# Two-layer pre-norm decoder on one core: the scale of the normalisation worked out by halves, the first half at the end of the stage ahead

## The chip, the cores and the metric

One core of a Trainium2 chip runs the whole kernel. The metric is the device time of one execution in microseconds (us). The kernel before took 1617.99 us, the median of three runs (1616.47 to 1618.22).

## The reference, cut to what matters

`x` is 32 batches of 128 tokens by 128 features. Two decoder layers of three sublayers each work on it, and each sublayer takes the normalised `x` and adds its result to `x`:

```python
def _layernorm(x, axis=-1, eps=1e-05):
    m = jnp.mean(x, axis=axis, keepdims=True)
    v = jnp.var(x, axis=axis, keepdims=True)
    return (x - m) / jnp.sqrt(v + eps)

# in words, with ln = _layernorm:
x = x + attn0(ln(x))       # 16 causal heads of 8; K and V projected, gelu(o) @ Wf + bf
x = x + cross0(ln(x), ctx) # 16 heads of 8 against ctx, with a mask
x = x + ffn0(ln(x))        # up to 512, butterflies, gelu, butterflies, down to 128
x = x + rotary(ln(x))      # 16 heads of 64, rotary positions
x = x + cross1(ln(x), ctx) # 16 heads of 8 against ctx
x = x + experts(ln(x))     # a shared network and the best 2 of 8 experts
```

The normalisation has neither scale nor bias of its own. So a token needs two numbers in each sublayer, `rstd` (one over the root of its variance plus 1e-5) and `shift` (minus its mean times `rstd`).

## The kernel before, in words

**Tiles and stages.** The 128 tokens of a batch lie on the 128 partitions, so `v_x` is 128 x 32 x 128 in SBUF for the whole run, and the mean and variance of every token lie in `v_moments` (128 x 32 x 2). Work goes by pairs of batches: `B` is 32, `NP` is 16 pairs. The program is a row of stages, one after the other, each with its own block of instructions for every engine, its own semaphores, and a barrier of all engines between two of them (`phase_semaphores`; its wait is L48 in the rows):

- `setup_phase` loads `x` and small weights, takes the first moments, and splits the mask `mask_Bx1x1xS2_ff0` into parts that it stores to DRAM;
- `narrow_attention` with kind "self" (names `self_...`), then `gelu_projection` (`wf_...`), which multiplies the gelu of the stored heads by `Wf` and adds to `x`;
- `narrow_attention` with kind "cross0" (`cross_...`), `ffn_phase` (`ffn_...`), `rotary_attention` (`rot_...`), `narrow_attention` with kind "cross1" (`cross_...` again), and `experts_phase` (`ex_...`).

**The scale of the normalisation.** Six stages, all but `setup_phase` and `gelu_projection`, begin with the same work over all 32 columns. VectorE adds 1e-5 to the variances (L89, into `v_vareps`), ScalarE takes the root (L108, into `v_root`), and VectorE makes `rstd` and `shift` in six operations, each of which waits for the one ahead (L91 to L101: a reciprocal, `v_newton` in three operations that make one Newton step, `v_rstd`, `v_shift`). ScalarE's table loads are placed by the compiler ahead of the first function that needs another table. Then every stage makes the normalised tile `xn` pair by pair: L767 in the narrow stages, L1129 in `ffn_phase`, L1384 in `rotary_attention`, L118 (`apply_ln`) in `experts_phase`. Each reads column `n` of `v_rstd` and `v_shift` for batch `n`.

**Where the moments come from.** When the sublayer's result of a pair is ready, VectorE adds it to `v_x` and takes its statistics: `update_x` (L130, L134, L138) in `gelu_projection`, `ffn_phase` and `experts_phase`, `update` (L722 to L728) in the cross stages, `add_y` (L1346 to L1350) in the rotary one.

**What sets the order.** There is no scheduler: each engine carries out its instructions in the order in which its stream is written. A stage is a pipeline over steps. In the attention stages the step `t` runs over `STEPS` (`NP + 7` in the narrow ones, `NP + 4` in the rotary one) and has eight parts `u`; every piece of work stands under a condition such as `u == 1 and has(t)`, where `has(n)` says that pair `n` exists. These streams are written out in full. The other stages go through `run_steps`: four steps written out, then a hardware loop of two steps per turn, then the last steps written out.

```python
    for t in range(peel):
        step(t, t % 2, exists)
    with eng.Fori(peel // 2, NP // 2) as i:
        step(i * 2, 0, lambda n: True)
        step(i * 2 + 1, 1, lambda n: True)
```

**Other work that the prediction's steps touch.** In `setup_phase` VectorE works on the mask's parts and then adds two biases (L240), and SyncE stores the parts (L178). In the narrow stages POOL begins with a memset of `cross_vals` (L493). In cross0 ScalarE takes the exponentials of the scores (L635) and copies the high halves of ffn weights (L674), of which VectorE makes the low halves (L783); VectorE also divides the outputs by their sums (reciprocal L694, product L700). In the rotary stage VectorE turns the projections (`rot_turns`, L1374, out of the PSUM bank `rot_proj`), POOL adds the turned parts (`rot_qk`, L1253), TensorE makes the projections (L1024 to L1026), the outputs (L1452) and their mix (L1462), and ScalarE copies outputs (L1298). In `experts_phase` POOL begins with three subtractions for the low halves of weights (L1543).

## Time and profile before

| | us |
|---|---|
| median of three runs | 1617.99 (1616.47 to 1618.22) |
| the profiled execution's own time | 1618.91 |
| its span in the trace | 1617.0 |
| TensorE matmuls busy | 1372.8 (85%) |
| TensorE weight loads busy | 1097.5 (68%) |
| VectorE (DVE) busy | 1144.4 (71%) |
| ScalarE (ACT) busy | 802.1 (50%) |
| GpSimd (POOL) busy | 754.3 (47%) |

The stages begin, by the first instruction behind each barrier, at 22.5 (self), 291.5 (`gelu_projection`), 332.4 (cross0), 613.6 (`ffn_phase`), 683.5 (rotary), 1195.5 (cross1) and 1428.2 us (`experts_phase`).

How to read it: the page gives each engine's busy time over the whole span, and the stages have different limits, so a share says little about a place. The timeline lists instructions in order of time: its start, how long it took, engine, line, operation, output and inputs with their shape, and in brackets the idle time of the engine ahead of it with what ended that. "SPq", "PEq" and the like are the engines' sequencers, which issue transfers and pass semaphores. The granted clock (PEclk) is TensorE's, as a share of full speed.

### The profile page before, as it was taken

How to read it: one execution, taken by the hardware profiler on the slowest of the kernel's cores; microseconds unless marked ns; L12 is line 12 of the kernel's file. 1: busy time of each engine (PE TensorE's matmuls, PEld its weight loads, DVE VectorE, ACT ScalarE, POOL GpSimd, SP SyncE). 2: the span in 40 equal slices, each digit the busy share in tenths (PEclk: the TensorE clock that was granted, in tenths of full speed). 3: DMA queues.
4: the chain of work that ended last, by engine and by line, in shares of the span. 5: the costliest groups of instructions: out<-in, count | busy, mean ns of one | idle time of the engine just before them, and what ended most of it. 6: DMA issues, size and time to landing. Idle time of an engine off the chain costs nothing. (4 is left out here: it accounts for less than half of the span.)

```text
span 1617.0 us, 44099 instructions
## 1 busy us (share of the span) xinstructions
PE 1372.8 (85%) x15720; PEld 1097.5 (68%) x15720; DVE 1144.4 (71%) x4141; ACT 802.1 (50%) x1969; POOL 754.3 (47%) x1091
## 2 busy tenths in 40 slices
PE   1699999848999997879999999999754887868998
PEld 0477767726676666757887778777533666658898
DVE  5677776478898755568778877787445666657877
ACT  1455555624555554425555565565522666543332
POOL 3877775055444321147666766666336544230000
PEclk9999999958999998989999999999975999868999
DMA  4433331045555330000000000000004444200000
GB/s 125 116 94 92 100 91 37 1 137 174 180 159 159 105 102 1 18 22 2 2 2 2 2 2 2 2 2 2 1 20 133 132 132 127 61 1 8 14 16 16
DMA packets 80627, 96.75 MB, mean 60 GB/s; under 512 B 11374, under 2 KB 71086, under 8 KB 75058
## 3 DMA queue, kind: packets, MB, share of 16 engines
q1 hardware_dynamic: 74978, 92.10, 19.4%
q10 hardware_dynamic: 5456, 2.12, 0.5%
q8 instruction: 116, 1.90, 0.5%
q14 instruction: 77, 0.63, 0.1%
HBM read 71.68 MB, written 21.00 MB: 57 GB/s over the span
## 5 line engine op out<-in xcount | busy, mean ns | idle before, releaser
L1253 POOL TENSOR_TENSOR rot_qk<-rot_turns 128x512 f32<-128x512 f32 x128 | 164.0, 1281 | 160.7 <-DVE rot_turns L1374 157.6
L635 ACT ACTIVATE cross_expT<-cross_scoreB 128x512 f32<-128x512 f32 x256 | 150.2, 600 | 104.6 <-PE cross_scoreB L820 91.8
L1291 ACT COPY rot_pT<-rot_turn 128x512 f32<-128x512 f32 x128 | 82.1, 641 | 161.9 <-PE rot_out L1452 157.0
L751 DVE CUSTOM_DVE_ANT_0 self_seen<-self_scoreA,v_causal 128x128 bf16<-128x128 f32 x512 | 113.5, 282 | 68.8 <-PE self_scoreA L820 68.8
L1244 POOL TENSOR_TENSOR rot_probs<-rot_probs,rot_inv 128x512 f32<-128x512 f32 x128 | 133.1, 1042 | 24.4 <-DVE rot_inv L1337 22.2
L1271 ACT ACTIVATE rot_probs<-rot_score,rot_negmax 128x128 f32<-128x128 f32 x512 | 142.6, 437 | 0.0
L751 DVE CUSTOM_DVE_ANT_0 cross_seen<-cross_scoreA,cross_mask_q 128x128 bf16<-128x128 f32 x512 | 117.4, 286 | 33.3 <-PE cross_scoreA L820 33.2
L744 DVE TENSOR_REDUCE cross_negmax<-cross_scoreA 128x4 f32<-128x512 f32 x128 | 87.3, 688 | 71.2 <-PE cross_scoreA L820 69.1
L1374 DVE TENSOR_TENSOR rot_turns<-rot_proj,v_rope_cos 128x512 f32<-128x512 f32 x128 | 87.8, 686 | 55.4 <-PE rot_proj L1026 55.3
L820 PE MATMUL cross_scoreA<-cross_ks,cross_qs 125*128 125x128 bf16 x1024 | 106.3, 230 | 21.3 <-DMA cross_ks<-mask_scratch 8.4
L820 PE MATMUL cross_scoreB<-cross_qs,cross_ks 128*128 128x128 bf16 x1024 | 105.7, 228 | 17.1 <-DMA cross_qs<-cross_mT 16.1
L527 POOL TENSOR_SCALAR_AFFINE_SELECT self_expT<-self_expT 128x512 f32<-128x512 f32 x128 | 80.5, 637 | 57.8 <-ACT self_expT L635 56.0
L820 PEld LDWEIGHTS cross_scoreB<-cross_qs,cross_ks 128*128 128x128 bf16 x1024 | 65.4, 102 | 57.2 <-issue 36.4
L820 PEld LDWEIGHTS cross_scoreA<-cross_ks,cross_qs 125*128 125x128 bf16 x1024 | 78.3, 103 | 34.6 <-issue 17.5
L813 PE MATMUL cross_scoreB<-cross_mask,v_ident_r 128*128 128x512 f32 x256 | 93.3, 446 | 5.9 <-DMA cross_qs<-cross_mT 5.6
L866 PE MATMUL cross_outb<-cross_expT,cross_vals 128*32 128x128 f32 x2048 | 84.6, 284 | 14.6 <-ACT cross_oS L597 14.5
L1685 DVE SCALAR_TENSOR_TENSOR v_x<-ex_y,v_gates,v_x 128x128 f32<-128x128 f32 (+1 forms) x256 | 78.1, 347 | 18.7 <-PE ex_y L1745 8.1
L1439 PE MATMUL rot_turn<-v_ident,rot_probs 128*128 128x128 f32 x512 | 80.5, 280 | 11.8 <-ACT rot_pT L1291 10.6
L1325 DVE TENSOR_REDUCE rot_negmax<-rot_score 128x4 f32<-128x512 f32 x128 | 81.7, 680 | 10.6 <-PE rot_score L1411 10.6
L513 POOL TENSOR_SCALAR cross_mpart<-cross_negmax 128x16 bf16<-128x16 f32 x64 | 21.1, 329 | 142.5 <-DVE cross_negmax L751 87.3
L635 ACT ACTIVATE self_expT<-self_scoreB 128x512 f32<-128x512 f32 x128 | 74.6, 603 | 26.0 <-PE self_scoreB L820 25.0
L1374 DVE TENSOR_TENSOR rot_turns<-rot_proj,v_rope_sin 128x512 f32<-128x512 f32 x128 | 87.0, 680 | 0.0
(301 smaller groups left out, 3999.0 us busy)
## 6 DMA issues: line engine op xcount, KB each, us to landing
stack_scratch<-cross_part SPq DMA_DIRECT2D x32, 384.0 KB, 2.6
cross_qs<-stack_scratch SPq DMA_DIRECT2D x64, 192.0 KB
cross_ks<-stack_scratch SPq DMA_DIRECT2D x64, 192.0 KB
stack_scratch<-self_part SPq DMA_DIRECT2D x16, 384.0 KB
self_qs<-stack_scratch SPq DMA_DIRECT2D x32, 192.0 KB
self_ks<-stack_scratch SPq DMA_DIRECT2D x32, 192.0 KB
v_w_up<-in_L_ffn_up_weights SPq DMA_DIRECT2D x9, 512.0 KB, 6.5
v_w_down<-in_L_ffn_down_weights SPq DMA_DIRECT2D x9, 512.0 KB, 7.3
```

What stands on the lines that cost most here:

```text
L635: act.activation(expT[:, j % 4, :], scoreB[j % 2][:], ACT.Exp).then_inc(exp_done, 1)
L744: dve.tensor_reduce(to, scoreA[u % 2][:].rearrange("p (h k) -> p h k", h=G), AX.X, ALU.max, negate=True).then_inc(max_done, 1)
L751: dve.tensor_tensor_reduce(seen[:, (8 * k + u) % 3, i, :], scoreA[u % 2][:, i * S:(i + 1) * S], hidden, -1.0, 3e38, ALU.add, ALU.min, to[: ...
L813: pe.matmul(out[:].rearrange("p (h k) -> p h k", h=G), v["ident_r"][:], m, start=(k == 0), stop=False)
L820: mm = pe.matmul(out[:, i * S:(i + 1) * S], stationary[0:rows, n % LANES, h, b * S:(b + 1) * S], moving[0:rows, n % LANES, h, b * S:(b + 1 ...
L866: mm = pe.matmul(outb[SLOT * i:SLOT * i + SLOT, at:at + S], vals[:, n % LANES, b, head(g, i), :], expT[:, g, i * S:(i + 1) * S], start=(g ...
L1244: pool.tensor_tensor(pr, pr, inv[:, un % RING, :].unsqueeze(2).to_broadcast([P, NG, S]), ALU.mult).then_inc(normed, 1)
L1253: pool.tensor_tensor(qk[:, n % 2, u % 2, u // 2], turns[:, i % 2, 0], turns[:, i % 2, 1, ::-1, :], ALU.add).then_inc(rotated, 1)
L1271: e = act.activation(probs[:, un % RING, g * S:(g + 1) * S], scoreb[strip][:, g * S:(g + 1) * S], ACT.Exp, bias=negmax[:, un % 8, g:g + 1])
L1291: act.copy(pT[:, un % 2, :], turnb[:]).then_inc(pT_ready, 1)
L1325: dve.tensor_reduce(negmax[:, un % 8, :], scoreb[strip][:].rearrange("p (h k) -> p h k", h=NG), AX.X, ALU.max, negate=True).then_inc(max_d ...
L1374: dve.tensor_tensor(turns[:, i % 2, k].rearrange("p h (b t) -> p h b t", b=2), of, v[table][:].unsqueeze(2).to_broadcast([P, 2, 2, S]), AL ...
```

## The change

The scale is worked out by halves of 16 columns (`HALF`). The helpers `ln_var`, `ln_root` and `ln_scale` take the columns and the semaphores' counts, and replace `ln_scale_dve` and `ln_scale_act`.

- **Columns 0 to 15** are scaled at the end of the stage ahead of the one that uses them. In `gelu_projection`: variance at `t == NP - 4`, chain behind the last update. In the cross stages at `t == NP + 4`: variance at `u == 0`, root on ScalarE at `u == 1`, chain at `u == 4`. In `ffn_phase`: variance at `t == NP`, chain at `t == NP + 2`, root behind ScalarE's last step. In the rotary stage: variance at `t == NP + 1`, chain at `t == NP + 3` (`u == 3`, ahead of the last `add_y`), root behind ScalarE's last step.
- **Columns 16 to 31** are scaled in the stage itself: variance and root at its start, the chain in its third step (`t == 2`). A wait for the chain (`ln_chain`) stands ahead of the `xn` of pair 8; in the hardware loops of `ffn_phase` and `experts_phase` it stands in every step.
- **`setup_phase`** scales all 32 columns for self; self has none of this work left. In setup the variance stands ahead of the mask's parts, the chain behind them, and the root behind ScalarE's issues of DMAs.
- **`gelu_projection`**'s VectorE stream is written out in full (`peel=NP`).

In `run_steps` and the helpers:

```diff
-    with eng.Fori(peel // 2, NP // 2) as i:
-        step(i * 2, 0, lambda n: True)
-        step(i * 2 + 1, 1, lambda n: True)
+    if peel < NP:
+        with eng.Fori(peel // 2, NP // 2) as i:
+            step(i * 2, 0, lambda n: True)
+            step(i * 2 + 1, 1, lambda n: True)
...
-def ln_scale_dve(dve, v, ln):
...
+def ln_var(dve, v, var_ready, b0, b1):
+    dve.tensor_scalar(v["vareps"][:, b0:b1], v["moments"][:, b0:b1, 1], EPS, None, ALU.add).then_inc(var_ready, 1)
+
+
+def ln_root(act, v, var_ready, count, root_ready, b0, b1):
+    act.wait_ge(var_ready, count)
+    act.activation(v["root"][:, b0:b1], v["vareps"][:, b0:b1], ACT.Sqrt).then_inc(root_ready, 1)
+
+
+def ln_scale(dve, v, root_ready, count, chain, b0, b1):
+
+
+    of = lambda name: v[name][:, b0:b1]
+    dve.wait_ge(root_ready, count)
+    dve.reciprocal(of("rstd0"), of("root")).then_inc(chain, 1)
+    dve.wait_ge(chain, 1)
+    dve.tensor_tensor(of("newton"), of("rstd0"), of("rstd0"), ALU.mult).then_inc(chain, 1)
+    dve.wait_ge(chain, 2)
+    dve.tensor_tensor(of("newton"), of("newton"), of("vareps"), ALU.mult).then_inc(chain, 1)
+    dve.wait_ge(chain, 3)
+    dve.tensor_scalar(of("newton"), of("newton"), -0.5, 1.5, ALU.mult, ALU.add).then_inc(chain, 1)
+    dve.wait_ge(chain, 4)
+    dve.tensor_tensor(of("rstd"), of("rstd0"), of("newton"), ALU.mult).then_inc(chain, 1)
+    dve.wait_ge(chain, 5)
+    dve.scalar_tensor_tensor(of("shift"), v["moments"][:, b0:b1, 0], -1.0, of("rstd"), ALU.mult, ALU.mult).then_inc(chain, 1)
```

VectorE in `setup_phase`:

```diff
+            dve.wait_ge(stat_ready, 2 * B)
+            ln_var(dve, v, var_ready, 0, B)
             dve.wait_ge(row_loaded, 16)
...
             dve.tensor_copy(maskpart[:, 2, :], row[:, 2, :]).then_inc(mask_chain, 2)
+            ln_scale(dve, v, root_ready, 1, ln_chain, 0, B)
             dve.wait_ge(small_loaded, 16 * len(small))
```

`narrow_attention`, ScalarE and then VectorE:

```diff
-            ln_scale_act(act, v, ln)
+            if cross:
+                ln_root(act, v, var_ready, 1, root_ready, HALF, B)
...
+                    if u == 1 and cross and t == NP + 4:
+                        ln_root(act, v, var_ready, 2, root_ready, 0, HALF)
...
-            ln_scale_dve(dve, v, ln)
+            if cross:
+                ln_var(dve, v, var_ready, HALF, B)
...
+                    if u == 7 and cross and t == 2:
+                        ln_scale(dve, v, root_ready, 1, ln_chain, HALF, B)
+                    if u == 0 and cross and t == NP + 4:
+                        dve.wait_ge(upd, 5 * HALF // 2)
+                        ln_var(dve, v, var_ready, 0, HALF)
+                    if u == 4 and cross and t == NP + 4:
+                        ln_scale(dve, v, root_ready, 2, ln_next, 0, HALF)
+                    if u == 1 and cross and t == HALF // 2:
+                        dve.wait_ge(ln_chain, LN_OPS)
                     if u == 1 and has(t):
```

`gelu_projection`, ScalarE and then VectorE:

```diff
                                        bias=v["L0_attn_bv"][:, j:j + 1]).then_inc(g_ready, 1)
             run_steps(act, step, 0)
+            ln_root(act, v, var_ready, 1, root_ready, 0, HALF)
...
             def step(t, p, has):
+                if t == NP - 4:
+                    dve.wait_ge(upd, UPDATES * HALF // 2)
+                    ln_var(dve, v, var_ready, 0, HALF)
                 if has(t):
                     dve.wait_ge(y_ready, t + 1)
                     update_x(dve, v, t, yb[p][:, 0:W2].rearrange("p (b d) -> p b d", b=2), passed["dve"], upd)
-            run_steps(dve, step, 0)
+            run_steps(dve, step, 0, peel=NP)
+            ln_scale(dve, v, root_ready, 1, ln_next, 0, HALF)
```

`ffn_phase`, ScalarE and then VectorE:

```diff
         def _(act):
-            ln_scale_act(act, v, ln)
...
             run_steps(act, step, 1)
+            ln_root(act, v, var_ready, 2, root_ready, 0, HALF)
...
-            ln_scale_dve(dve, v, ln)
+            ln_var(dve, v, var_ready, HALF, B)
 
             dve.memset(xn[:, :, :, D - 1:D], 1.0)
 
             def step(t, p, has):
+                if isinstance(t, int) and t == NP:
+                    dve.wait_ge(upd, UPDATES * HALF // 2)
+                    ln_var(dve, v, var_ready, 0, HALF)
+                if isinstance(t, int) and t == NP + 2:
+                    ln_scale(dve, v, root_ready, 2, ln_next, 0, HALF)
                 if has(t):
                     wait(dve, xT_ready, t - 1)
+                    if not isinstance(t, int):
+                        dve.wait_ge(ln_chain, LN_OPS)
                     for b in range(2):
                         n = t * 2 + b
                         dve.tensor_scalar(xn[:, p, b:b + 1, 0:D - 1], v["x"][:, bass.ds(n, 1), 0:D - 1],
                                           v["rstd"][:, bass.ds(n, 1)], v["shift"][:, bass.ds(n, 1)],
                                           ALU.mult, ALU.add).then_inc(ln_done, 1)
+                if isinstance(t, int) and t == 2:
+                    ln_scale(dve, v, root_ready, 1, ln_chain, HALF, B)
```

`rotary_attention`, ScalarE's end and then VectorE:

```diff
                         copy_values(t - 1, u // 4 * 2 + 1)
+            ln_root(act, v, var_ready, 2, root_ready, 0, HALF)
...
-            ln_scale_dve(dve, v, ln)
+            ln_var(dve, v, var_ready, HALF, B)
 
...
+                    if u == 4 and t == 2:
+                        ln_scale(dve, v, root_ready, 1, ln_chain, HALF, B)
+                    if u == 4 and t == NP + 1:
+                        dve.wait_ge(upd, 3 * HALF)
+                        ln_var(dve, v, var_ready, 0, HALF)
+                    if u == 3 and t == NP + 3:
+                        ln_scale(dve, v, root_ready, 2, ln_next, 0, HALF)
+                    if u == 0 and t == HALF // 2:
+                        dve.wait_ge(ln_chain, LN_OPS)
```

`experts_phase`, VectorE:

```diff
         @block.vector
         def _(dve):
-            ln_scale_dve(dve, v, ln)
+            ln_var(dve, v, var_ready, HALF, B)
 
             def router(t, p, has):
                 q = 1 - p
                 if has(t):
                     wait(dve, xT_ready, t - 1)
+                    if not isinstance(t, int):
+                        dve.wait_ge(ln_chain, LN_OPS)
                     for b in range(2):
                         apply_ln(dve, v, xn[:, p, b:b + 1, :], t * 2 + b, ln_done)
+                if isinstance(t, int) and t == 2:
+                    ln_scale(dve, v, root_ready, 1, ln_chain, HALF, B)
                 n = t - 2
```

In `setup_phase` the root stands at the end of ScalarE's stream: `ln_root(act, v, var_ready, 1, root_ready, 0, B)`. In the rotary and the experts' stage ScalarE's stream begins with `ln_root(act, v, var_ready, 1, root_ready, HALF, B)`.

How instructions move, at three places. The rows show, for one engine, the number of the instruction in the engine's order, the line (of the kernel that is listed), the operation, output and inputs, and the output's size. ACT at the end of cross0, behind the last exponential, before:

```order
624 L635 ACTIVATE cross_expT<-cross_scoreB 128x512
625 L674 ACTIVATE v_wkT<-v_w_up 128x512
626 L597 COPY cross_oS<-cross_outb 128x256
627 L674 ACTIVATE v_wkT<-v_w_up 128x512
628 L674 ACTIVATE v_wvT<-v_w_down 128x512
629 L617 COPY cross_onT<-cross_endb 128x128
630 L674 ACTIVATE v_wvT<-v_w_down 128x512
631 L617 COPY cross_onT<-cross_endb 128x128
```

and with the change, where L648 is the exponential, L96 the root, L689 the copies of weights' high halves, L610 and L630 the copies of outputs:

```order
625 L648 ACTIVATE cross_expT<-cross_scoreB 128x512
626 L96 ACT_TABLE_LOAD
627 L96 ACTIVATE v_root<-v_vareps 128x16
628 L689 ACTIVATE v_wkT<-v_w_up 128x512
629 L610 COPY cross_oS<-cross_outb 128x256
630 L689 ACTIVATE v_wkT<-v_w_up 128x512
631 L689 ACTIVATE v_wvT<-v_w_down 128x512
632 L630 COPY cross_onT<-cross_endb 128x128
```

A table load and the root now stand between the last exponential and the copy of the weights' high half that followed it. DVE in the same step, `t == NP + 4`, before:

```order
2399 L783 SCALAR_TENSOR_TENSOR v_wkT<-v_w_up,v_wkT 128x512
2400 L694 RECIPROCAL cross_recip<-cross_endb 128x16
2401 L700 TENSOR_TENSOR cross_on<-cross_endb,cross_recip 128x128
2402 L783 SCALAR_TENSOR_TENSOR v_wkT<-v_w_up,v_wkT 128x512
2403 L783 SCALAR_TENSOR_TENSOR v_wvT<-v_w_down,v_wvT 128x512
2404 L694 RECIPROCAL cross_recip<-cross_endb 128x16
```

and with the change, where L710 and L716 are the reciprocal and the product of the outputs, L808 the weights' low halves:

```order
2422 L808 SCALAR_TENSOR_TENSOR v_wkT<-v_w_up,v_wkT 128x512
2423 L710 RECIPROCAL cross_recip<-cross_endb 128x16
2424 L716 TENSOR_TENSOR cross_on<-cross_endb,cross_recip 128x128
2425 L104 RECIPROCAL v_rstd<-v_root 128x16
2426 L106 TENSOR_TENSOR v_newton<-v_rstd 128x16
2427 L108 TENSOR_TENSOR v_newton<-v_newton,v_vareps 128x16
2428 L110 TENSOR_SCALAR v_newton<-v_newton 128x16
2429 L112 TENSOR_TENSOR v_rstd<-v_rstd,v_newton 128x16
2430 L114 SCALAR_TENSOR_TENSOR v_shift<-v_moments,v_rstd 128x16
2431 L808 SCALAR_TENSOR_TENSOR v_wkT<-v_w_up,v_wkT 128x512
2432 L808 SCALAR_TENSOR_TENSOR v_wvT<-v_w_down,v_wvT 128x512
2433 L710 RECIPROCAL cross_recip<-cross_endb 128x16
```

The six operations L104 to L114 stand behind the product of the first batch and ahead of two weights' low halves and of the second batch's reciprocal. DVE in the third step of the rotary stage, before (L1374 the turns, L1334 and L1337 the sums of the weights and their reciprocals):

```order
2528 L1325 TENSOR_REDUCE rot_negmax<-rot_score 128x4 x2
2529 L1374 TENSOR_TENSOR rot_turns<-rot_proj,v_rope_cos 128x512
2530 L1374 TENSOR_TENSOR rot_turns<-rot_proj,v_rope_sin 128x512
2531 L1374 TENSOR_TENSOR rot_turns<-rot_proj,v_rope_cos 128x512
2532 L1374 TENSOR_TENSOR rot_turns<-rot_proj,v_rope_sin 128x512
2533 L1334 TENSOR_REDUCE rot_sums<-rot_probs 128x8
2534 L1337 RECIPROCAL rot_inv<-rot_sums 128x8
2535 L1374 TENSOR_TENSOR rot_turns<-rot_proj,v_rope_cos 128x512
```

and with the change (L1427 the turns, L1378 and L1381 the sums and the reciprocals):

```order
2558 L1369 TENSOR_REDUCE rot_negmax<-rot_score 128x4 x2
2559 L1427 TENSOR_TENSOR rot_turns<-rot_proj,v_rope_cos 128x512
2560 L1427 TENSOR_TENSOR rot_turns<-rot_proj,v_rope_sin 128x512
2561 L104 RECIPROCAL v_rstd<-v_root 128x16
2562 L106 TENSOR_TENSOR v_newton<-v_rstd 128x16
2563 L108 TENSOR_TENSOR v_newton<-v_newton,v_vareps 128x16
2564 L110 TENSOR_SCALAR v_newton<-v_newton 128x16
2565 L112 TENSOR_TENSOR v_rstd<-v_rstd,v_newton 128x16
2566 L114 SCALAR_TENSOR_TENSOR v_shift<-v_moments,v_rstd 128x16
2567 L1427 TENSOR_TENSOR rot_turns<-rot_proj,v_rope_cos 128x512
2568 L1427 TENSOR_TENSOR rot_turns<-rot_proj,v_rope_sin 128x512
2569 L1378 TENSOR_REDUCE rot_sums<-rot_probs 128x8
2570 L1381 RECIPROCAL rot_inv<-rot_sums 128x8
```

The chain stands between two pairs of turns, which both read the bank `rot_proj`.

## Rows read from the trace of the kernel before

**Rows 1.** Windows, steady rotary stage: us, busy PE PEld DVE ACT POOL, PEclk, DMA share, GB/s

```profile
740.00:1180.00 440.00, 422.64 (x4799) 339.01 (x4792) 333.92 (x588) 250.67 (x730) 275.28 (x247) 0.99 0.01 2
```

**Rows 2.** The table load and the root, all six of each, in the view of line 108

```profile
L108 ACT ACT_TABLE_LOAD  x6: 1283/1283/1283, 22.5 to 1429.9; - x6
L108 ACT ACTIVATE v_root<-v_vareps x6: 229/229/230, 23.8 to 1431.2; 128x32 f32<-128x32 f32 x6
```

**Rows 3.** Timeline, end of setup and start of self: start us, us, engine line op

```profile
20.08 0.34 SPq L178 DMA_DIRECT2D mask_scratch<-maskpart  x1
...
20.32 0.27 DVE L240 TENSOR_TENSOR v_ffn_bias<-v_L_ffn_b_con,v_L_ffn_down_bias 128x128 f32<-128x128 f32 x1
...
22.52 0.20 DVE L89 TENSOR_SCALAR v_vareps<-v_moments 128x32 f32<-128x32 f32 x1 [1.93 <-PEq L48]
...
25.54 0.65 DVE L767 TENSOR_SCALAR self_xn<-v_x,v_rstd,v_shift 128x128 f32<-128x128 f32 x2
```

**Rows 4.** Timeline, start of cross0

```profile
332.38 2.66 POOL L493 MEMSET cross_vals<- 128x3072 f32 x1 [46.74 <-POOLq L48]
...
332.43 2.66 DVE L89 TENSOR_SCALAR v_vareps<-v_moments 128x32 f32<-128x32 f32 x1 [0.74 <-PEq L48]
...
336.89 0.60 DVE L767 TENSOR_SCALAR cross_xn<-v_x,v_rstd,v_shift 128x128 f32<-128x128 f32 x2
```

**Rows 5.** Timeline, end of gelu_projection

```profile
326.87 1.86 PEld L1007 LDWEIGHTS wf_y<-v_L_attn_Wf,wf_g 128*128 128x128 f32 x16 [0.30 <-ACT wf_g L990]
...
329.93 0.42 DVE L130 TENSOR_TENSOR v_x<-v_x,wf_y 128x256 f32 x1 [0.15 <-DVE v_moments L138]
...
331.51 0.17 DVE L138 COPY v_moments<-v_aggr 128x4 f32 x1
```

**Rows 6.** Timeline, end of cross0 and start of ffn

```profile
603.55 0.60 ACT L635 ACTIVATE cross_expT<-cross_scoreB 128x512 f32<-128x512 f32 x1
...
605.84 0.66 DVE L783 SCALAR_TENSOR_TENSOR v_wkT<-v_w_up,v_wkT 128x512 fp32r<-128x512 f32 x1
...
608.52 0.26 DVE L694 RECIPROCAL cross_recip<-cross_endb 128x16 f32<-128x16 f32 x1 [0.33 <-PE cross_endb L893]
...
613.62 0.18 DVE L89 TENSOR_SCALAR v_vareps<-v_moments 128x32 f32<-128x32 f32 x1 [1.21 <-PEq L48]
...
616.66 0.34 DVE L1129 TENSOR_SCALAR ffn_xn<-v_x,v_rstd,v_shift 128x127 f32<-128x127 f32 x1
```

**Rows 7.** Timeline, end of ffn

```profile
678.21 0.84 ACT L1114 ACTIVATE ffn_g<-ffn_hid,v_L_ffn_up_bias 128x256 f32<-128x256 f32 x2 [2.07 <-PE ffn_hid L1026]
...
681.19 0.42 DVE L130 TENSOR_TENSOR v_x<-v_x,ffn_y 128x256 f32<-128x256 f32 x1 [2.10 <-PE ffn_y L1173]
```

**Rows 8.** Timeline, third step of the rotary stage

```profile
723.11 1.28 POOL L1253 TENSOR_TENSOR rot_qk<-rot_turns 128x512 f32<-128x512 f32 x1 [0.87 <-DVE rot_turns L1374]
...
724.46 0.69 DVE L1374 TENSOR_TENSOR rot_turns<-rot_proj,v_rope_cos 128x512 f32<-128x512 f32 x1 [1.43 <-PE rot_proj L1026]
```

**Rows 9.** Timeline, end of the rotary stage and start of cross1

```profile
1191.01 0.59 ACT L1298 COPY rot_oT<-rot_out 128x512 f32<-128x512 f32 x1 [1.88 <-PE rot_out L1452]
...
1193.74 0.29 DVE L1346 TENSOR_TENSOR v_x<-v_x,rot_mix 128x128 f32<-128x128 f32 x1 [2.93 <-PE rot_mix L1462]
...
1200.82 0.60 DVE L767 TENSOR_SCALAR cross_xn<-v_x,v_rstd,v_shift 128x128 f32<-128x128 f32 x2
```

**Rows 10.** Timeline, end of cross1

```profile
1422.21 1.09 ACT L635 ACTIVATE cross_expT<-cross_scoreB 128x512 f32<-128x512 f32 x2
...
1425.35 0.26 DVE L694 RECIPROCAL cross_recip<-cross_endb 128x16 f32<-128x16 f32 x1 [0.59 <-PE cross_endb L893]
```

**Rows 11.** Timeline, start of the experts' stage

```profile
1430.21 2.34 POOL L1543 TENSOR_TENSOR v_L_ffn_ew_halves<-v_L_ffn_ew,v_L_ffn_ew_halves 128x1024 fp32r<-128x1024 f32 x1
...
1431.83 0.78 DVE L93 TENSOR_TENSOR v_newton<-v_rstd 128x32 f32<-128x32 f32 x1
...
1433.53 1.11 DVE L118 TENSOR_SCALAR ex_xn<-v_x,v_rstd,v_shift 128x128 f32<-128x128 f32 x4
```

37 lines of the change are left out of this document (12 added, 25 removed).

## The prediction

> **What bounds the kernel now.** I read the page first, then the timeline around each of the six places where a stage begins with the scale of the normalisation, then the view of line 108, and last the windows. The page says that TensorE carries the kernel, and in the rotary stage's steady part it is busy for 422.64 of 440 us at a granted clock of 0.99 [rows 1]. Nothing that the change does reaches into such a stretch for more than some instructions. What matters is the seams: there TensorE waits, the chain runs over VectorE (DVE), ScalarE (ACT) and back, and every stage hangs on its first `xn`. The reader is to see at a seam three things: when the stage begins, when its first `xn` begins, and which engine worked last in the stage ahead.
>
> At a seam today stand the variance, a table load and a root on ACT, and six small DVE operations. The load takes 1.283 us and the root 0.229, in all six places [rows 2]. In self the variance begins at 22.52 and the first `xn` at 25.54, 3.02 us later; the root ends at about 24.03 (begun at 23.8), so the six operations take 1.51 us [rows 2, 3]. In ffn the same distance is 3.04 us (613.62 to 616.66) [rows 6], and the rotary stage repeats it. In cross0 it is 4.46 us, since the variance alone takes 2.66 us there beside a POOL memset of 2.66 us [rows 4]; cross1 repeats that with a larger memset.
>
> **The change, seam by seam.** I count each as what the first `xn` gains, less what the stage ahead gets longer and what the second half's chain costs inside. A chain over 16 columns instead of 32 I take as 1.34 us: one reciprocal of 16 columns takes 0.26 us [rows 6] where the chain of 1.51 us holds one of 32, which saves 0.1, and the other five I let shrink by 0.01 to 0.02 each. Its bounds are 1.2 and 1.51.
>
> *Setup to self.* The chain moves into setup behind the mask's parts. DVE's last instruction there ends at 20.59, but self began only at 22.5, because the store of the mask, issued at 20.08, had to land [rows 3]. Now DVE does 0.2 more ahead of the mask and 1.51 behind it, 1.9 with what stands between, and ends at 22.5, behind the store. Where DVE is last, the next stage begins 0.7 later (331.68 to 332.38) [rows 4, 5], so self begins at 23.2 and setup is 0.7 us longer. The table load costs nothing there: it stands behind ACT's DMA issues, no one queues behind it, and its 1.283 us lie beside DVE's work on the mask's parts. Self has neither variance nor root, so all 3.02 us vanish. Net 2.3 faster (2.0 to 2.7).
>
> *To cross0.* The POOL memset is still the first thing, and the variance still waits beside it until 335.1; `xn` can follow at about 335.3 instead of 336.89, which is 1.6, not 4.5. The projection stage ends on DVE at 331.68 (331.51 and 0.17) [rows 5]. There DVE was late: the last product was ready at 328.73 (326.87 and 1.86), and its update began only at 329.93. An update takes 1.75 us, less than TensorE's step of 1.86 [rows 5], so DVE, now written out without the loop's register work, keeps up; its update begins at 328.75 and ends at 330.5, and the new chain of 1.34 brings it to 331.85. So the stage stays as long, +0.15. If DVE stayed late as now, it would be +1.34. In cross0's third step the second half's chain meets a short idle stretch with POOL at work: +0.3 (0 to 0.7). Net 1.15 faster (0.75 to 1.6).
>
> *To ffn.* ACT's last exponential ends at 604.15, and load and root behind it last to 605.67; the copy of the weights' upper half behind them ends at 606.3, while DVE took it up at 605.84 until now [rows 6]: +0.45. Then DVE does the chain ahead of two corrections and of the reciprocal that stood at 608.52 [rows 6]; that reciprocal had 0.33 of idle time before it, all used up by the same shift, so the chain comes on top, +1.05. The stage ends 1.5 later (1.1 to 1.8). The start gains 2.8 (3.04 without the 0.18 of the variance and a little between), the second half's chain takes 0.1 back. Net 1.2 faster (0.8 to 1.7).
>
> *To the rotary stage.* The last Gelu ends at 679.05, load and root at 680.58, the chain at 681.95; the last update stood at 681.19 [rows 7]: +0.76. The start gains 2.8. In the third step the chain goes where DVE waits 1.43 us for TensorE before the turns at 724.46 [rows 8]: long enough for 1.34, but POOL works from 723.11 to 724.39. With nothing of the chain hindered the cost is 0; with all of it behind POOL's operation it is 1.1. I take 1.0, by the nearest row, a 0.19 us product of this very chain that took 0.78 beside POOL and ended as POOL's did, at 1432.6 [rows 11]. Net 1.05 faster (0.9 to 2.05).
> The Trainium skill, page "SBUF — State Buffer", section "Who interferes with whom", says that a VectorE instruction with two SBUF inputs, or in a two-port mode, waits out a GpSimd instruction that reads SBUF. By that the rotary chain costs what I took; without it the whole sum is 1.0 to 1.4 us more gain.
>
> *To cross1.* The last copy of outputs ends at 1191.60, load and root at 1193.13, the chain at 1194.47, the add stood at 1193.74 [rows 9]: +0.73. The `xn` of 1200.82 [rows 9] comes right behind variance and memset, 1.6 earlier. Net 0.87 faster (0.6 to 1.05).
>
> *To the experts.* ACT's last exponential ends at 1423.30, load and root at 1424.83, the chain at 1426.2; the reciprocal behind it stood at 1425.35 [rows 10]: +0.85. At the start the four `xn` ran from 1433.53 to 1434.64 [rows 11]. Now they go between POOL's three subtractions, and the last of them gets behind the long one (2.34 us, from 1430.21 today [rows 11], then about a microsecond later), so it ends at 1433.8: 0.85 gained. The loop of the router has one more wait in each of twelve steps of DVE, 0.04 each (by what stands between two operations of the chain, each of which has a wait ahead of it), 0.5 together. Net 0.5 slower (0.6 faster to 1.3 slower).
>
> **Sum.** 2.3 + 1.15 + 1.2 + 1.05 + 0.87 - 0.5 = 6.1 us faster. The profiled execution took 1618.91 us, of which its span is 1617.0; it goes to 1612.8. The median of the runs shown is 1617.99, 0.92 below it, so the forecast is 1611.9.
>
> Load and root now lie near the end of four stages with nothing to cover them, and there I priced the load at the row's 1.283; the root begins at 23.8, where the load, begun at 22.5, ends [rows 2].
> The Trainium skill, page "ScalarE: Activation LUTs", section "What ACT_TABLE_LOAD costs", gives 1.283 us and a drain of about 1.38 behind it for every switch; by that the four ends would take 5.5 us of the gain. No such drain stands between load and root in this trace [rows 2].
>
> **The rivals.**
> 1. *The insertions cost nothing.* The idle stretches hold the chains and DVE is not hindered by POOL: back come 0.3 in cross0, 1.0 in the rotary stage, 0.1 in ffn, 0.5 in the loop and 0.6 of the expected 1.5 at cross0's end. 8.6 faster, 1609.4. For it: the places are idle ones [rows 8]. Against it: the blocked product [rows 11]. Chance 0.18.
> 2. *The starts are held by something else.* Behind the first `xn` of the three attention stages stand memsets and transfers; if those set the first scores, self, cross0 and cross1 give back what their starts gained (2.3, 1.6 and 1.6) and only 0.6 is left: 1617.4. For it: the memset of 2.66 us shows that such work does hold a start [rows 4]. Against it: those memsets and transfers themselves follow that `xn` [rows 3, 4]. Chance 0.08.
> 3. *The load costs more where it has work ahead of it.* If it can't begin before ACT has emptied, for as long as the two exponentials take that stand ahead of it in cross1 (1.09 us [rows 10]), at each of the four ends, 4.4 of the 6.1 us go: 1616.3. Against it: rows 2. Chance 0.04. It is the case in which that page's drain shows.
> 4. *Slower.* In the rotary stage TensorE and DVE pass one projection bank back and forth. A chain of 1.3 us at the wrong moment could put them out of step, so that TensorE's waits lengthen and its granted clock falls from 2.4 to 1.2 GHz for part of every step. If the granted clock of the 440 us came down from 0.99 [rows 1] to 0.96, the busy 422.64 us would grow by 13.2, and the kernel would take 1625.1. It decides below a clock of 0.976, where the growth eats the 6.1. Against it: TensorE has 96% of that stretch, and the change adds two short insertions to it. Chance 0.03.
> That the change does not do what it says (a load again at each start) is ruled out by the order of the instructions: as many loads as before, each moved.
>
> **How the numbers follow.** The forecast's case, 3.7 to 8 us faster, has 0.67. A measurement of this kernel can tell about 0.2%, 3.2 us, from no change. Faster by more: 0.67, rival 1's 0.18 and 0.01 of rival 2, together 0.86. Within: the rest of 2 and rival 3, together 0.11. Slower: 0.03. The bounds of the unknown terms add to 3.7 and 9.7 faster if all fall one way; the range holds them with a little on the slow side, 1608.3 to 1615.0. Rivals 2 to 4, 0.15 together, lie outside, and little of the tails.
>
> **What would show it.** Right: first `xn` 0.1 us behind self's begin and 0.25 behind ffn's; cross0's and cross1's behind the memset; the projection stage no longer than 40.3 us; ffn's and the rotary stage's last additions 0.7 to 0.8 later against their stage's begin; cross0's last part 1.5 longer; the second operation of the rotary chain ending with POOL's. Wrong: chains that run at 0.19 per operation beside POOL (rival 1), first scores at an unchanged distance from the stage's begin (rival 2), a gap behind the loads (rival 3), a clock under 0.98 in the rotary stage (rival 4).

## The result and the profile after

The changed kernel took 1607.64 us (median of eight runs, 1604.07 to 1612.53) against 1618.24 for the kernel before on the same chip: a ratio of 0.9933, 95% interval 0.9918 to 0.9948, or 10.6 us faster. The forecast was 1611.9, with a range of 1608.3 to 1615.0. The profiled execution took 1607.66 us, and the head of its page reads:

```profile
span 1605.9 us, 44056 instructions
## 1 busy us (share of the span) xinstructions
PE 1369.5 (85%) x15720; PEld 1094.2 (68%) x15720; DVE 1152.2 (72%) x4176; ACT 801.7 (50%) x1974; POOL 750.0 (47%) x1091
```

No engine has less to do: TensorE's and GpSimd's instructions are as many as before, VectorE has 35 more and ScalarE 5. Of the 11.1 us of span that are gone, 3.3 are busy time of TensorE (1372.8 before) and 7.8 are time in which it waited. The stages show where. The table takes each stage from its first instruction to the first of the next, as a mean over the four profiles of the kernel before and the three of the changed one that there are (experiments `old_again`, `old_third`, `old_fourth`, `again`, `again_later`), with the extremes, and beside it the forecast's terms for that stage. The end of a stage that the first half's scale makes longer counts in that stage, and what the next stage's start gains counts in the next.

| stage | before, mean (extremes) | after, mean (extremes) | difference | forecast |
|---|---|---|---|---|
| setup | 22.52 (22.41 to 22.74) | 23.02 (22.86 to 23.10) | +0.50 | +0.7 |
| self | 269.06 (268.41 to 269.85) | 266.26 (265.66 to 266.98) | -2.80 | -3.02 |
| gelu_projection | 41.24 (40.70 to 41.87) | 41.36 (40.60 to 41.75) | +0.12 | +0.15 |
| cross0 | 280.88 (279.99 to 281.26) | 281.60 (281.24 to 281.83) | +0.72 | +0.2 |
| ffn | 69.96 (69.80 to 70.24) | 68.38 (68.25 to 68.57) | -1.58 | -1.94 |
| rotary | 511.50 (511.06 to 511.91) | 512.35 (510.31 to 516.01) | +0.85 | -1.07 |
| cross1 | 232.73 (230.36 to 234.10) | 230.81 (229.65 to 232.72) | -1.92 | -0.75 |
| experts | 188.89 (188.84 to 189.04) | 186.17 (186.13 to 186.20) | -2.72 | -0.35 |

**The experts' stage** is the one that misses its term by far and repeats to 0.1 us. The timeline of its start in the changed kernel (L91 variance, L124 `xn`, L1597 GpSimd's subtractions, L104 and L106 the second chain's first two operations):

```profile
1419.77 0.56 DVE L91 TENSOR_SCALAR v_vareps<-v_moments 128x16 f32<-128x16 f32 x1 [1.11 <-PEq L48]
1419.86 5.01 DVE L124 TENSOR_SCALAR ex_xn<-v_x,v_rstd,v_shift 128x128 f32<-128x128 f32 x6
...
1421.76 2.35 POOL L1597 TENSOR_TENSOR v_L_ffn_ew_halves<-v_L_ffn_ew,v_L_ffn_ew_halves 128x1024 fp32r<-128x1024 f32 x1
...
1424.79 0.24 DVE L104 RECIPROCAL v_rstd<-v_root 128x16 f32<-128x16 f32 x1
...
1425.07 0.43 DVE L106 TENSOR_TENSOR v_newton<-v_rstd 128x16 f32<-128x16 f32 x1
...
1426.34 1.00 DVE L124 TENSOR_SCALAR ex_xn<-v_x,v_rstd,v_shift 128x128 f32<-128x128 f32 x2
```

The first `xn` follows 0.13 us behind the stage's first instruction (1419.73), where it stood 5.33 behind it [rows 11]. The six of the second row are the first three pairs, and they go between GpSimd's subtractions: the fourth, held by the second short one, ends at 1421.89, 0.13 behind the begin of the long one, and the second pair's transposes follow at 1421.94. Only the third pair (the fifth `xn` took 2.38 us) and the chain wait for the long one, which ends at 1424.11. The sixth `xn` ends at 1424.87, 5.14 us into the stage. In the kernel before the third pair came behind the whole chain,

```profile
1434.92 0.60 DVE L118 TENSOR_SCALAR ex_xn<-v_x,v_rstd,v_shift 128x128 f32<-128x128 f32 x2 [0.27 <-PE ex_y L1698]
```

and ended 7.32 us into the stage: 2.18 us are won there, and they last. At the router's end, TensorE's first product behind the router begins 27.17 us into the stage:

```profile
1446.90 0.55 PE L1055 MATMUL ex_gate<-v_hT_all,v_L_ffn_sw_halves 128*128 128x256 f32 x1
```

and in the kernel before 29.37 us into it:

```profile
1457.57 0.55 PE L1024 MATMUL ex_gate<-v_hT_all,v_L_ffn_sw_halves 128*128 128x256 f32 x1
```

2.20 us are won, where the forecast had 0.85 at the start less 0.5 in the loop.

**Cross0's start.** Rows of the timeline (POOL L505 the memset, L91 the variance, L792 the `xn`):

```profile
329.35 2.66 POOL L505 MEMSET cross_vals<- 128x3072 f32 x1 [46.55 <-POOLq L48]
329.39 2.65 DVE L91 TENSOR_SCALAR v_vareps<-v_moments 128x16 f32<-128x16 f32 x1 [0.76 <-PEq L48]
329.48 2.70 DVE L792 TENSOR_SCALAR cross_xn<-v_x,v_rstd,v_shift 128x128 f32<-128x128 f32 x2
...
332.24 0.69 PE L956 MATMUL cross_frontb<-v_ident,cross_xn 128*128 128x128 f32 x2 [6.42 <-DVE cross_xn L792]
```

The memset ends at 332.01, the variance at 332.04, the first `xn` (begun at 329.48, 2.63 us) at 332.11 and the second at 332.18. Variance and `xn` stood in the memset's shadow together, not one behind the other. The first transpose comes 2.89 us into the stage instead of 5.17 (337.55 in the kernel before, whose stage begins in [rows 4]): 2.28 won, 1.6 forecast. In cross1 it is 3.74 instead of 6.02, again 2.28. In cross0's third step the second half's chain took 2.25 us in all three profiles of the change, where the forecast took 1.34 for its work. One operation of it was held:

```profile
353.19 1.01 DVE L110 TENSOR_SCALAR v_newton<-v_newton 128x16 f32<-128x16 f32 x1
```

It takes 0.17 elsewhere, and it ended at 354.20; an addition of GpSimd (L573) ended at 354.18.

**The projection's end and cross0's end.** In both fences L104 is the chain's reciprocal; in the first L136 and L144 belong to the last update, in the second L96 is load and root, L808 a weight's low half, L710 the second batch's reciprocal:

```profile
325.86 0.42 DVE L136 TENSOR_TENSOR v_x<-v_x,wf_y 128x256 f32<-128x256 f32 x1 [0.36 <-PE wf_y L1034]
...
327.27 0.17 DVE L144 COPY v_moments<-v_aggr 128x4 f32<-128x4 f32 x1
327.35 0.25 DVE L104 RECIPROCAL v_rstd<-v_root 128x16 f32<-128x16 f32 x1
```

```profile
600.41 1.28 ACT L96 ACT_TABLE_LOAD   x1
...
601.70 0.21 ACT L96 ACTIVATE v_root<-v_vareps 128x16 f32<-128x16 f32 x1
...
603.57 0.24 DVE L104 RECIPROCAL v_rstd<-v_root 128x16 f32<-128x16 f32 x1
...
604.78 0.69 DVE L808 SCALAR_TENSOR_TENSOR v_wkT<-v_w_up,v_wkT 128x512 fp32r<-128x512 f32 x1
...
605.98 0.25 DVE L710 RECIPROCAL cross_recip<-cross_endb 128x16 f32<-128x16 f32 x1
```

The last update of the projection began 37.1 us into the stage instead of 38.4, and the chain took the rest: the stage is as long as before. From cross0's last exponential to the next stage it is 11.30 us, 10.07 before (9.82 to 10.08 in the four profiles): +1.25, forecast +1.5.

**The rotary stage's third step** (L1296 `rot_qk`, L106 the chain's first product, L108 the next, L1427 the turns):

```profile
716.02 1.28 POOL L1296 TENSOR_TENSOR rot_qk<-rot_turns 128x512 f32<-128x512 f32 x1 [0.77 <-DVE rot_turns L1427]
716.13 1.21 DVE L106 TENSOR_TENSOR v_newton<-v_rstd 128x16 f32<-128x16 f32 x1
...
717.37 0.18 DVE L108 TENSOR_TENSOR v_newton<-v_newton,v_vareps 128x16 f32<-128x16 f32 x1
...
718.09 0.68 DVE L1427 TENSOR_TENSOR rot_turns<-rot_proj,v_rope_cos 128x512 f32<-128x512 f32 x1
```

The product, 0.17 us elsewhere, took 1.21 and ended at 717.34, GpSimd's operation at 717.30.

### The profile page after: what moved, and what is told of

Same layout as the page of the kernel before. It is cut to its first block and busy times, and to the rows that moved or that the text cites. A ratio compares the mean times of both kernels' runs of the same rounds, so it can differ in the third digit from the quotient of the medians.

```text
span 1605.9 us, 44056 instructions
## 1 busy us (share of the span) xinstructions
PE 1369.5 (85%) x15720; PEld 1094.2 (68%) x15720; DVE 1152.2 (72%) x4176; ACT 801.7 (50%) x1974; POOL 750.0 (47%) x1091
## 5 line engine op out<-in xcount | busy, mean ns | idle before, releaser
L1296 POOL TENSOR_TENSOR rot_qk<-rot_turns 128x512 f32<-128x512 f32 x128 | 163.9, 1280 | 161.5 <-DVE rot_turns L1427 158.5
L648 ACT ACTIVATE cross_expT<-cross_scoreB 128x512 f32<-128x512 f32 x256 | 150.1, 600 | 105.0 <-PE cross_scoreB L845 90.8
L1334 ACT COPY rot_pT<-rot_turn 128x512 f32<-128x512 f32 x128 | 81.9, 640 | 163.5 <-PE rot_out L1505 157.9
L1427 DVE TENSOR_TENSOR rot_turns<-rot_proj,v_rope_cos 128x512 f32<-128x512 f32 x128 | 87.8, 686 | 54.1 <-PE rot_proj L1057 53.0
L539 POOL TENSOR_SCALAR_AFFINE_SELECT self_expT<-self_expT 128x512 f32<-128x512 f32 x128 | 80.2, 635 | 57.9 <-ACT self_expT L648 56.1
L648 ACT ACTIVATE self_expT<-self_scoreB 128x512 f32<-128x512 f32 x128 | 74.7, 603 | 26.4 <-PE self_scoreB L845 25.3
L1427 DVE TENSOR_TENSOR rot_turns<-rot_proj,v_rope_sin 128x512 f32<-128x512 f32 x128 | 87.1, 680 | 0.0
```

The costliest lines, as they stand in the source:

```text
L648: act.activation(expT[:, j % 4, :], scoreB[j % 2][:], ACT.Exp).then_inc(exp_done, 1)
L1296: pool.tensor_tensor(qk[:, n % 2, u % 2, u // 2], turns[:, i % 2, 0], turns[:, i % 2, 1, ::-1, :], ALU.add).then_inc(rotated, 1)
L1334: act.copy(pT[:, un % 2, :], turnb[:]).then_inc(pT_ready, 1)
L1427: dve.tensor_tensor(turns[:, i % 2, k].rearrange("p h (b t) -> p h b t", b=2), of, v[table][:].unsqueeze(2).to_broadcast([P, 2, 2, S]), AL ...
```

## The experiments

Every stage length below is taken as in the table.

**`again`, `old_again`, `again_later`, `old_third`, `old_fourth`: the same two kernels once more.** No edit.

> The changed kernel once more, to tell how far its stages differ from one execution to the next. Theory 1, the gains are all of the seams: every stage keeps its length within 0.3 us of the first profile (setup 23.1, self 265.7, projection 40.6, cross0 281.7, ffn 68.3, rotary 510.7, cross1 229.7, experts 186.2) and the ratio to the kernel before is 0.9933 within 0.001. Theory 2, what came on top of the forecast is the chance of one execution: the short stages repeat, but self, cross0 and cross1, which wait for transfers, differ by 1 to 3 us, cross1 above all, which in the first profile was 2.35 us shorter than my terms give.

> The kernel before once more, for the same reason. Theory 1: setup 22.5, self 269.1, projection 40.8, cross0 281.2, ffn 69.9, rotary 511.9, cross1 232.8, experts 188.8, each within 0.3 us. Theory 2: the same in projection, ffn and experts, and 1 to 3 us off in self, cross0 or cross1.

`again`: 1608.29 us, ratio 0.9952 (0.9935 to 0.9969). Setup, ffn, rotary and experts repeated within 0.4 us; self came at 266.98 instead of 265.66, cross1 at 232.72 instead of 229.65. `old_again`: 1616.42 us, cross1 230.36 instead of 232.75, cross0 279.99 instead of 281.24. So theory 2, with a miss in the projection: of the 2.35 us by which cross1 beat my terms in the first profile, 1.2 remain in the table's means, and 0.7 of these are the start's. The projection is at 40.6 to 40.8 or at 41.5 to 41.9 us in both kernels, which neither theory had. Where it is the longer, TensorE's first `wf_y` product comes 4.01 us into the stage instead of 3.05, and the granted clock of the first 8.5 us is 0.50 instead of 0.60 to 0.64 (`old_again` and `again` against the first profiles).

> The changed kernel once more, to settle the size of its gain, which was 0.9933 of the kernel before in one series and 0.9952 in another. The stage lengths that repeat (2.0 us in setup and self together, 2.3 less 1.3 in cross0, 1.5 in ffn, 1.5 in the rotary stage, 2.3 less 0.7 in cross1, 2.7 in the experts' stage, 0.2 in the projection) add to 9.9 us, 0.9939. The forecast's 6.1 us would be 0.9962.

1611.30 us, ratio 0.9971 (0.9954 to 0.9989): 4.7 us. The interval holds the forecast's 0.9962, not the 0.9939 of the parts that repeat. The rotary stage of its profile took 516.01 us. The two sets of windows cover the last 40 us of that stage, `again` first, then `again_later` (us, busy PE PEld DVE ACT POOL, granted clock, DMA share, GB/s):

```profile
1151.70:1161.70 10.00, 7.22 (x108) 5.68 (x109) 4.13 (x6) 4.66 (x14) 4.08 (x4) 1.00 0.01 2
1161.70:1171.70 10.00, 6.40 (x50) 4.26 (x48) 4.79 (x9) 6.31 (x21) 3.47 (x4) 0.75 0.00 0
1171.70:1181.70 10.00, 7.57 (x52) 6.37 (x52) 0.76 (x3) 2.67 (x6) 0.60 (x1) 0.74 0.01 2
1181.70:1191.70 10.00, 6.27 (x60) 5.41 (x60) 2.59 (x12) 3.66 (x6) 0.00 (x0) 1.00 0.00 0
```

```profile
1157.40:1167.40 10.00, 8.34 (x118) 6.75 (x116) 3.44 (x8) 2.77 (x8) 2.04 (x2) 0.91 0.00 1
1167.40:1177.40 10.00, 6.54 (x42) 5.01 (x39) 2.85 (x4) 5.57 (x17) 4.08 (x4) 0.60 0.00 0
1177.40:1187.40 10.00, 7.50 (x50) 5.65 (x51) 0.76 (x3) 2.25 (x4) 0.00 (x0) 0.67 0.01 2
1187.40:1197.40 10.00, 6.67 (x56) 5.79 (x52) 2.78 (x14) 3.16 (x5) 0.23 (x1) 0.84 0.00 0
```

Nearly the same work (270 and 266 matmuls in the rows) ran at a granted clock of 1.00, 0.75, 0.74 and 1.00 in one execution and at 0.91, 0.60, 0.67 and 0.84 in the other. From the last turns to cross1's begin it is 57.28 and 62.76 us, at a mean granted clock of 0.88 and 0.78.

> The kernel before, a third profile. Between the last turns of the rotary stage and cross1's begin the two profiles of before took 56.5 and 56.8 us; of ten profiles that carry the change five took 57.2 to 57.3, two 57.9, and three 59.7 to 62.8, where TensorE's granted clock was at 0.5 to 0.7 near the stage's end. If such long ends belong to the kernel whatever the change, before has them too: with three in ten, four profiles of before show one in three cases out of four. If the change makes them (load, root and chain lengthen a gap of TensorE), before stays at 56.5 to 56.8.

> The same, a fourth profile; and its times against the same kernel before, in five rounds, which tell how far a ratio of two equal kernels strays: 1.000 within 0.002 if the intervals given so far are right, while the change's three ratios (0.9933, 0.9952, 0.9971) lie further apart than that.

(In that text the count of the ten was off: four stand at 57.2 to 57.3, two at 57.9, four at 59.7 to 62.9.) `old_third` took 1621.15 us and `old_fourth` 1616.63; their ends took 56.21 and 56.26 us. So none of four profiles of before has a long end, and four of ten with the change have. Four in a row without one would still come 13 times in 100 if the chance were the same four in ten (0.6 to the fourth power). The clock goes with the length: over this end it is 0.78 in the two longest (62.76 and 62.85), 0.83 and 0.86 in the other two (60.15 and 59.72), 0.88 in the six, and 0.88 to 0.91 in the four of before. Whether load, root and chain at the stage's end make the long ends is open. The ratio of the kernel before to itself was 1.0016 (0.9996 to 1.0035), 2.2 us from none.

**`rolled`: the projection's VectorE in a loop again.**

```diff
-                if t == NP - 4:
-                    dve.wait_ge(upd, UPDATES * HALF // 2)
-                    ln_var(dve, v, var_ready, 0, HALF)
...
-            run_steps(dve, step, 0, peel=NP)
+            run_steps(dve, step, 0)
+            ln_var(dve, v, var_ready, 0, HALF)
             ln_scale(dve, v, root_ready, 1, ln_next, 0, HALF)
```

> The changed kernel with the projection stage's VectorE in a hardware loop again, the variance behind it. By the prediction's step (in the loop VectorE falls behind TensorE's products by 1.2 us) the chain of 1.34 comes on top of the late last update, and variance and root, about 0.5, with it: projection 42.2 to 42.7 us instead of 40.6, time 1.6 to 2.1 us longer than the change. By the rival, that the writing-out did nothing and the chain hides in the barrier: projection 41.3 or less.

42.51 us, with TensorE's first product 3.04 into the stage as in the change's 40.60: 1.9 longer. The last update and what follows it (L91 the variance, L114 the chain's last):

```profile
327.02 0.42 DVE L136 TENSOR_TENSOR v_x<-v_x,wf_y 128x256 f32 x1 [0.15 <-DVE v_moments L144]
...
328.80 0.17 DVE L91 TENSOR_SCALAR v_vareps<-v_moments 128x16 f32<-128x16 f32 x1
...
329.26 0.25 DVE L104 RECIPROCAL v_rstd<-v_root 128x16 f32<-128x16 f32 x1 [0.28 <-ACT v_root L96]
...
330.38 0.17 DVE L114 SCALAR_TENSOR_TENSOR v_shift<-v_moments,v_rstd 128x16 f32<-128x16 f32 x1
```

That update stands 38.27 us into the stage, 37.11 in the change: the loop is late by 1.16, as the prediction's step had it (1.2). The other 0.7 us are the variance and the root, which the edit moves behind the loop too. Written out, the stream leaves room for the whole chain. The time was 1610.21 us, ratio 0.9961 (0.9944 to 0.9977), which alone would not tell it from the change.

**`memset_behind`: GpSimd's memset behind the first `xn`.**

```diff
                 if cross:
+                    pool.wait_ge(ln_done, 2)
                     pool.memset(vals[:], 0.0).then_inc(vals_set, 1)
```

> The changed kernel, but in cross0 and cross1 GpSimd's memset of the values waits for the first pair of xn. If the memset alone holds the start (VectorE's variance and xn stood in its shadow for 2.7 us in cross0 and 3.5 in cross1), the first transpose comes 0.9 us behind the stage's begin instead of 2.9 (cross0) and 3.8 (cross1), and since GpSimd then waited 4.4 and 4.1 us for the first copy of q and k, the memset still ends ahead of that copy: cross0 1.5 to 2 us shorter, cross1 2 to 3, together 4 us. By the rival, that VectorE's own memsets of query rows get into the memset's shadow in place of the xn, the first scores come no earlier and the time stays within 1 us.

```profile
332.02 0.59 DVE L793 TENSOR_SCALAR cross_xn<-v_x,v_rstd,v_shift 128x128 f32<-128x128 f32 x2
...
332.67 0.69 PE L957 MATMUL cross_frontb<-v_ident,cross_xn 128*128 128x128 f32 x2 [4.32 <-DVE cross_xn L793]
332.68 2.66 POOL L506 MEMSET cross_vals<- 128x3072 f32 x1 [48.53 <-DVE cross_xn L793]
...
337.62 1.15 POOL L569 TENSOR_TENSOR cross_rest<-cross_qk,cross_part 128x512 f32<-128x512 f32 x1 [1.96 <-ACT cross_part L680]
```

The `xn` take 0.3 us each, the first transpose comes 0.78 us into both cross stages, and the memset ends at 335.34, ahead of the first copy of q and k. Cross0 took 277.90 us and cross1 224.82, both shorter than expected, and the kernel 1602.39 us, ratio 0.9918 (0.9898 to 0.9937), where `again`, in the same series, had 0.9952. The first transposes account for 2.1 and 3.0 us; cross1 is 6.0 below the change's mean, and it differs by 3 us between executions of the change. More profiles narrow this down: the three with the memset behind (this one, `both`, `all_four`) have cross1 at 224.8, 230.1 and 225.4, mean 226.8, against 230.8 in the six that share the change's code there (226.8 to 232.7), and cross0 at 278.4 against 281.0 in seven. So 4.0 and 2.7 us, of which the transposes are 3.0 and 2.1. Not all moves well: the second half's chain in cross1 takes 3.38 us in these three, where it took 1.56.

**`experts_undone`: the change without its last seam.** Cross1 ends as before (its three conditions say `kind == "cross0"`), ScalarE's root in the experts' stage takes all 32 columns, and VectorE there has:

```diff
-            ln_var(dve, v, var_ready, HALF, B)
+            ln_var(dve, v, var_ready, 0, B)
+            ln_scale(dve, v, root_ready, 1, ln_chain, 0, B)
+            dve.wait_ge(ln_chain, LN_OPS)
...
-                    if not isinstance(t, int):
-                        dve.wait_ge(ln_chain, LN_OPS)
...
-                if isinstance(t, int) and t == 2:
-                    ln_scale(dve, v, root_ready, 1, ln_chain, HALF, B)
```

> The change without its last seam: cross1 ends as before, and the experts' stage begins with variance, load, root and the chain over all 32 columns, with no second chain and no wait in the loop. My forecast's terms for this seam: stage 0.35 us shorter with the change (0.85 won at the start, 0.5 lost in the loop), cross1 0.85 longer, so undoing it makes the kernel 0.5 us faster than the change. What the first traces say against it: stage 2.67 us shorter with the change, so here 188.8 us instead of 186.2, cross1 0.6 to 0.9 shorter behind its last exponential, the kernel 1.8 to 2.1 us slower than the change.

The first product behind the router came back to 29.37 us, and cross1's end, from its last exponential on, went from 6.21 to 5.50. So the seam wins 2.20 and pays 0.71. The stage took 189.50 us. The kernel's 1613.27 (ratio 0.9975, 0.9949 to 1.0001) cannot be told from the change's; the parts, which repeat, refute my terms' sign for this seam (0.5 slower).

**`waits_tripled`: three waits for one in the router's loop.**

```diff
                     if not isinstance(t, int):
-                        dve.wait_ge(ln_chain, LN_OPS)
+                        for count in (LN_OPS - 2, LN_OPS - 1, LN_OPS):
+                            dve.wait_ge(ln_chain, count)
```

> The change with three waits in place of one in each step of the experts' router loop. My forecast's term (0.04 us for a wait in each of twelve steps) makes the loop 1.0 us longer; the rival, that VectorE has slack in the loop and a wait that is fulfilled costs nothing on the path, leaves the distance of two steps at 2.92 us and the stage at 186.1 to 186.2.

The result lies between the two. The first product behind the router came at 27.60 us instead of 27.17, 0.43 for 24 waits more, 0.018 each. At that rate the change's twelve cost 0.2, not 0.5.

**`halves_behind`: GpSimd's long subtraction behind the router.**

```diff
-            for i, name in enumerate(split):
+            for i, name in enumerate(split[:2]):
...
             run_steps(pool, step, 0)
+            low_half(2, split[2])
```

(`low_half` holds the wait and the subtraction of the loop's body.)

> The change, but GpSimd's long subtraction (2.35 us, the low half of the experts' weights) stands behind its router steps instead of ahead of them. If that subtraction is what held the third pair's xn and the second chain (1421.8 to 1424.1), the router's last step and the exponential behind it come 1.5 to 2 us earlier against the stage's begin, and the stage gets 0 to 0.5 shorter, since TensorE's first gates then wait for the subtraction. By the rival, that transposes and ScalarE's copies set the router's pace from its begin, the exponential comes no earlier and the stage gets longer by up to 2.

```profile
1422.75 2.53 DVE L124 TENSOR_SCALAR ex_xn<-v_x,v_rstd,v_shift 128x128 f32<-128x128 f32 x6
...
1425.20 0.24 DVE L104 RECIPROCAL v_rstd<-v_root 128x16 f32<-128x16 f32 x1
```

```profile
1447.12 2.34 POOL L1597 TENSOR_TENSOR v_L_ffn_ew_halves<-v_L_ffn_ew,v_L_ffn_ew_halves 128x1024 fp32r<-128x1024 f32 x1
...
1447.48 0.42 ACT L1625 ACTIVATE ex_score<-ex_logits 128x256 f32<-128x256 f32 x1
...
1449.52 0.58 PE L1055 MATMUL ex_gate<-v_hT_all,v_L_ffn_sw_halves 128*128 128x256 f32 x1 [2.29 <-POOL v_L_ffn_ew_halves L1597]
```

The six `xn` end 2.5 us earlier, and so does the exponential: 24.86 us into the stage instead of 27.33. TensorE's first product then waits for the moved subtraction (26.90), and the stage takes 185.08 us, 1.1 less, more than the 0 to 0.5 expected: 0.3 of it at that product and 0.8 behind it, in `all_four` too, which nothing here explains. The subtraction was what held the start.

**`both` and `all_four`: the rotary chain in the first step, and then all of it together.** `both` is `memset_behind` with

```diff
-                    if u == 4 and t == 2:
+                    if u == 3 and t == 0:
                         ln_scale(dve, v, root_ready, 1, ln_chain, HALF, B)
```

> The memset behind the first xn, and the rotary stage's second chain in its first step behind the low half of hT, where VectorE and GpSimd are idle for 1.7 us. If GpSimd's rot_qk, which held that chain's first product for 1.21 us in the third step, is its whole cost, the rotary stage takes 0.6 to 0.7 us less than 510.3 (509.6 to 509.7), and the kernel as much less than with the memset alone. By the rival, that the start of the stage is the critical place, the stage takes 510.3 or more.

```profile
677.93 0.24 DVE L104 RECIPROCAL v_rstd<-v_root 128x16 f32<-128x16 f32 x1
...
678.21 0.17 DVE L106 TENSOR_TENSOR v_newton<-v_rstd 128x16 f32<-128x16 f32 x1
...
679.04 0.17 DVE L114 SCALAR_TENSOR_TENSOR v_shift<-v_moments,v_rstd 128x16 f32<-128x16 f32 x1
...
679.75 0.69 DVE L1428 TENSOR_TENSOR rot_turns<-rot_proj,v_rope_cos 128x512 f32<-128x512 f32 x1 [0.54 <-PE rot_proj L1058]
```

Every operation of the chain at its own 0.17 to 0.24 us, and it ends 0.54 ahead of the first turns. The seventeenth turns came 49.32 us into the stage, against 50.01 in the change (mean of three), and the last at 452.21 against 453.04: 0.7 to 0.8 won and kept (in `all_four` 49.26 and 452.54). The stage itself took 511.92, not 509.7, since this execution had one of the long ends. 1601.94 us, ratio 0.9915 (0.9892 to 0.9937).

`all_four` adds `halves_behind` and moves ffn's second chain to its fourth step, between the low half of `hT` and the update.

> The memset behind the first xn, the rotary chain in the first step, the long subtraction behind the router, and the second chain of the two-layer network's stage in its fourth step, between the low half of hT and the update, where VectorE was idle for 1.98 us. In the third step that chain held the low half of hT (begun at 615.71 us in the change's first profile, where its input was ready at 613.92). If that is what the stage lost between its first Gelu and its 17th (13.9 to 14.2 us instead of 13.2 to 13.6), ffn takes 67.7 to 67.9 us instead of 68.4, experts 185.1, and the kernel 0.991 of before or less. By the rival, that the fourth step's update is what TensorE waits for, ffn stays at 68.4 or gets longer.

ffn 68.11 us: not 67.7 to 67.9. Its 17th Gelu stands 17.85 us into the stage, 17.92 in `both`, so the chain's move won 0.1. What the stage lost is elsewhere. Windows of the first 12 us of ffn, before and then the change (columns as above):

```profile
613.60:617.60 4.00, 0.29 (x2) 0.29 (x2) 2.42 (x12) 1.50 (x2) 0.16 (x1) 0.50 0.00 0
617.60:621.60 4.00, 3.70 (x17) 2.97 (x17) 2.94 (x7) 2.87 (x5) 2.71 (x4) 0.51 0.00 0
621.60:625.60 4.00, 4.00 (x35) 3.79 (x34) 1.11 (x4) 1.96 (x6) 0.05 (x1) 1.00 0.02 4
```

```profile
611.10:615.10 4.00, 2.96 (x11) 2.23 (x12) 3.73 (x12) 2.12 (x4) 2.19 (x3) 0.50 0.00 0
615.10:619.10 4.00, 4.00 (x25) 4.00 (x25) 1.86 (x8) 2.90 (x8) 0.73 (x1) 0.63 0.00 0
619.10:623.10 4.00, 4.00 (x35) 3.80 (x34) 2.33 (x9) 1.84 (x5) 0.29 (x1) 1.00 0.02 4
```

The change gives TensorE 2.96 us of work in the first four where it had 0.29, but all of it at a granted clock of 0.50, and the mean of the second four is 0.63 where it was 0.51: the clock rose about 1 us earlier, the work began 2.9 us earlier. So part of the earlier start is work done at 1.2 GHz: 2.9 us won at the first transpose are 2.3 at the 17th Gelu. They are lost between the third and the fifth Gelu, which lie 0.98 us apart in the first profile of before (granted clock 1.00), 1.44 in `old_again`, the same kernel with the clock at 0.50 for most of it, 1.71 in the change and 1.58 in `all_four` (0.50 for most of it). No run changes the clock alone.

Experts took 185.09 us as expected; the kernel 1603.12, ratio 0.9925 (0.9905 to 0.9946), not the 0.991 expected. The three versions with the memset behind, 0.9915 to 0.9925, cannot be told from each other. Against the change in the same series two of them are faster, 0.9918 against 0.9952 and 0.9925 against 0.9971 (for `both` there is none); the change's first series, 0.9933, is within their intervals.

## Why the prediction was wrong, and where it was right

- **The step that failed is the term "to the experts"**: 0.5 slower forecast; 2.2 at the start and in the loop (0.35 forecast), less 0.7 at cross1's end (0.85 forecast), is 1.5 faster by the parts that repeat (2.0 by stage lengths: the work behind the router took 159.0 us instead of 159.5, which nothing here explains, and in `memset_behind`, with the same code there, 159.9). The mechanism was named right (`xn` among GpSimd's subtractions), but I put the fourth `xn` behind the long subtraction, and it was the fifth that got there. So two pairs were on their way when the wait came, the sixth `xn` ended 2.18 us earlier than before, and this lead was kept to the router's end. `experts_undone` and `halves_behind` show both sides of it. The loop's waits were priced at 0.5 and cost 0.2.
- **Cross0's and cross1's starts** were short by 0.7 each: I had let `xn` follow the blocked variance, but all three end with the memset. In cross0 it did not last: the mean lead is 2.3 us at the first product of scores, 0.9 at the fifth exponential and 0.7 at the 33rd (101.0 to 100.3). I had 0.3 for the second half's chain there, which took 2.25 with its held operation; whether that makes the whole loss is open.
- **Self** (2.3 net) held: 2.80 less 0.50. First transpose 0.96 us into the stage instead of 3.78; at the 33rd product of scores 2.6 of the 2.8 were left. The load in setup ran at 8.81, 9 us ahead of its root and not beside the mask's parts; it cost nothing either way.
- **The projection** held to 0.1 us; its 40.3 as an upper mark did not. It did not fit my own term either, since the stage took 40.8 before and +0.15 gives 41.0, and the stage differs by 1.1 between executions of either kernel.
- **ffn**: end +0.66 us behind the last Gelu (5.62 for 4.96; +0.76 forecast); of the lead at the start 0.6 was lost inside, where I had 0.1 for the chain. `all_four` moves the chain and wins 0.1 of it; that TensorE's clock took the rest is read from the windows and not tested by itself.
- **The rotary stage**: the lead of 2.93 us at the first turns was 2.24 at the 17th, so the chain cost 0.7 (1.0 forecast), by the mechanism forecast, and `both` wins it back. The trace agrees with the rule of the Trainium skill, page "SBUF — State Buffer", section "Who interferes with whom", that a VectorE instruction with two SBUF inputs contends with a GpSimd instruction that reads SBUF: the product, 0.17 us elsewhere, took 1.21 and ended with GpSimd's operation. Against the mean of before (56.44 us from the last turns on) the end was 0.8 to 1.5 us longer in six of the ten (0.73 forecast) and 3.3 to 6.4 in four, which was in no term.
- **The load at the ends**: rival 3 is out. Load 323.73 with 1.28 us, root at 325.02; 600.41 with 1.28, root at 601.70; and the load at 600.41 begins 0.02 us behind the end of the last exponential. The drain of about 1.38 us that the Trainium skill, page "ScalarE: Activation LUTs", section "What ACT_TABLE_LOAD costs", gives beside the load does not stand in these places either: from load to root it is 0.01 us. Rival 1 is out, since the insertions cost what the rows above show, though its time, 1609.4, is nearer to the first series than mine. Rival 2 is out: the first products of scores came 2.8, 2.3 and 2.4 us earlier in self, cross0 and cross1 (means). Rival 4 in its place is out: the granted clock from 740 to 1140 us is 1.00 in both kernels.
- **The size.** By stage means the change is worth 6.8 us; by its three ratios 10.8, 7.8 and 4.7, mean 7.8; by the forecast 6.1. That the stage means come so near the forecast is in part luck: rotary (1.9 us slower than its term, by the long end of one of the three profiles) and cross0 (0.5) offset the experts' stage (2.4 faster) and cross1 (1.2). The range missed the first series by 0.7 us, while the later two series lie inside it by their ratios. Of the 4.5 us between forecast and that series, 2.4 are the experts' stage. The rest is not one cause that repeats: the ratio of equal kernels strayed by 2.2, and self and the two cross stages differ by 1 to 4 us between executions of one kernel. My range had no term for that.

## What to carry to other kernels

Taking work out of a stage's start is worth at most what the first consumer on TensorE gains, and what else runs there decides it: look up which operation of the other engines stands over the start, and move that one first (one wait ahead of a memset brought two stages' first transposes forward by 2.1 and 3.0 us). Put a short chain where both VectorE and GpSimd are idle, not only VectorE. Take profiles of both kernels more than once before a difference of some us between two stages is explained.

## What the runs showed of the hardware

- While GpSimd's memset of 128x3072 ran, two VectorE instructions started 0.04 and 0.13 us behind it and both ended with it (332.01; 332.04 and 332.11), and the third ended 0.07 later. Held together they cost one wait.
- A long end of the rotary stage came with a lower granted clock: 62.76 us at a mean of 0.78 in `again_later`, 57.28 us at 0.88 in `again`, the same program.
- In ffn TensorE's first transpose moved from 3.69 to 0.75 us behind the stage's begin, but the granted clock rose only about 1 us earlier: its mean from 4 to 8 us was 0.51 before and 0.63 after, and 1.00 from 8 us on in both profiles. TensorE worked at 0.50 for longer ahead of the rise.
- A table load began 0.02 us behind the ScalarE instruction ahead of it and the root 0.01 us behind the load (600.41 and 601.70 in the changed kernel).
